# The attention's mask made by ScalarE for the next 125 destinations, and counts loaded as 128 rows

## The chip, the cores and the metric

The kernel runs on one core of one Trainium2 chip. The metric is device time of one execution in microseconds (us), as the median of several runs. Engines are called TensorE (PE, with PEld for its weight loads), VectorE (DVE), ScalarE (ACT), POOL (GpSimd) and SyncE (SP), which issues most of the DMAs.

## The reference

Two graph layers over 3125 nodes of 128 features and 100000 edges (`src`, `dst`, sorted by `dst`), each with a residual and a layer norm. The first is a message-passing layer of two steps. The second, where the change lies, is an attention over each node's incoming edges:

```python
q, k, v = feature @ Wq + bq, feature @ Wk + bk, feature @ Wv + bv
s = jnp.sum(q[dst] * k[src], axis=-1)
m = jax.ops.segment_max(s, dst, num_segments=n)
e = jnp.exp(s - m[dst])
denom = jax.ops.segment_sum(e, dst, num_segments=n)
w = e / denom[dst]
agg = jax.ops.segment_sum(w[:, None] * v[src], dst, num_segments=n)
deg = jax.ops.segment_sum(jnp.ones_like(s), dst, num_segments=n)
v_out = jnp.where(deg[:, None] > 0, agg, v)
return jax.nn.relu(v_out @ Wl + bl)
```

## The kernel before

**Message passing** (to about 2280 us). Edges go in 98 groups of 8 x 128. POOL gathers source rows by indirect DMA, TensorE spreads, sums and transposes, and besides a matrix of edge counts is built: `C_tab[d, s]` says how often the edge from s to d occurs. It lies in DRAM as 3136 x 3136 fp32 (`C_rows`, one row of 12.5 KB for each destination).

**Preparation of the attention** (about 2280 to 2330 us). VectorE adds the residual (`sum_chunk`, L1008) in chunks of 500 nodes, TensorE centres and transposes (L1302, L1313), ScalarE copies, then queries, values and a shift for each destination are made (L1323, L1331, and 50 one-column matmuls at L1343).

**Attention** (`NB` = 25 blocks of `BLK` = 125 destinations). It is dense: every block's scores against all 3136 source columns (`NC`) are made, those without an edge are hidden by a mask, and exponents are multiplied by the counts. For block b:

- SyncE: `load_counts(b)` (L450) brings 125 rows of `C_rows` to `cnt[:, b % 2]`. Two buffers; the load of b + 2 is issued once the multiply of b is done (semaphore `s_mul`).
- POOL: makes the mask of b (L589): 0 where a count is above 0, `BIG / 2` where it is 0, as bf16 in `mask[:, b % 2]`, in two instructions, 896 and 2240 columns wide. The loop over b is all that POOL does in this stage; it runs as soon as the counts are there and the mask's buffer is free.
- TensorE: `scores` (L1354), 7 pieces of 448 columns, in pairs that share two PSUM banks (`PAIRSC`: four pairs, the last with one piece). Each is two fp32 matmul records in the trace.
- VectorE: `lowest` (L1065) for each pair adds the mask, keeps the sum in `score` and takes the row minimum; `bias` (L1075, L1078) makes the exponent's bias.
- ScalarE: `exponents` (L713) in three parts, 1000, 1000 and 1136 columns.
- VectorE: `multiply` (L1086) by the counts, the same three parts.
- TensorE: `turn` (L1368) transposes four source groups of 125 into one bank, ScalarE's `back` (L719) copies the bank to `turned`, TensorE's `gather_values` (L1379) multiplies it with the values. Seven rounds j (`TURNS`).
- VectorE: `finish_rows` (L1097 to L1114) and `finish_stats` (L1120) for the block's 125 rows; after blocks 8, 16, 22 and 24 (`FLUSH`) ScalarE takes a square root (L733), which needs another table, VectorE normalises the rows so far (L1127, L1134), and SyncE stores them (L460).

The work is a pipeline of one block ahead, written out by hand in each engine's order. TensorE's order sets the pace: in each round j of block b, `turn(b, j)`, then `gather_values(b, j - 1)`, then up to two pieces of `scores(b + 1)`, so that the scores of the next block are made in rounds 0 to 3. VectorE's order is the four `lowest` of b + 1, its `bias`, its three `multiply`, then the finishing steps of b. ScalarE's order is the copies of rounds 0 to 4, exponent 0 of b + 1, copy 5, exponent 1, copy 6, exponent 2. A bank of scores is reused after the minimum over it (`s_min`), and a step of ScalarE or TensorE waits only for what it reads or overwrites.

"Step from one block to the next" in this document is the time from `turn(b, 0)` to `turn(b + 1, 0)`, or between two other transposes one block apart.

Of the kernel before, what the change touches and what calls it, by code (L numbers as in the profile page):

```python
# [6 lines left out]
ALU, ACT, AX = mybir.AluOpType, mybir.ActivationFunctionType, mybir.AxisListType  # L7

P = 128
# [10 lines left out]
SLOTS = 4  # L20
TILES = NG * TG
BIG = 3.0e38
EPS = 1e-5


# [2 lines left out]
NC = HI * LO  # L28
# [6 lines left out]
BLK = 125  # L35
NB = N // BLK
SC = 448
PAIRSC = ((0, 2), (2, 2), (4, 2), (6, 1))
# [5 lines left out]
def build(nc, x, idx, dst_pm, dst_gm, src_pm, w, out):  # L44
# [7 lines left out]
    C_rows = C_tab.rearrange("(d h) n -> d (h n)", h=HI)  # L52

    with ExitStack() as ctx:
        def sb(name, shape, dt=F32):
            return ctx.enter_context(nc.sbuf_tensor(name, shape, dt))
# [4 lines left out]
        def sem(name):  # L61
            return ctx.enter_context(nc.semaphore(name))

        def sems(name, *dims):
            if not dims:
                return sem(name)
            return [sems(f"{name}_{k}", *dims[1:]) for k in range(dims[0])]
# [8 lines left out]
        centre = sb("centre", [P, P])  # L76
        unused = sb("unused", [P, 1])
        eps_c = sb("eps_c", [P, 1])
        dst0 = sb("dst0", [P, TILES])
        dst_rel = sb("dst_rel", [P, TILES])  # L80
        rowsI = sb("rowsI", [NG, TG * P], I32)
# [53 lines left out]
        def col(k):  # L135
            return cols[:, k:k + 1]
# [19 lines left out]
        def part(size):  # L156
            nonlocal at
            at += size
            return arena[:, at - size:at]
# [11 lines left out]
        t1 = part(2 * 500).rearrange("p (u n) -> p u n", u=2)  # L171

        at = 0
        cnt = part(2 * NC)[0:BLK, :].rearrange("p (u n) -> p u n", u=2)
        mask = part(NC).bitcast(BF16)[0:BLK, :].rearrange("p (u n) -> p u n", u=2)
        score = part(2 * NC)[0:BLK, :].rearrange("p (u n) -> p u n", u=2)
        turned = part(N)[0:BLK, :]
# [46 lines left out]
        def rows_ps(c):  # L224
# [34 lines left out]
        cnt_ld, mask_done = sems("cnt_ld", 2), sem("mask_done")  # L259
        s_ps, s_min, s_row, s_bias, s_exp, s_mul = (sem(n) for n in (  # L260
            "s_ps", "s_min", "s_row", "s_bias", "s_exp", "s_mul"))
# [63 lines left out]
        def _(sp):  # L325
# [121 lines left out]
                sp.nop(nofuse=True)  # L447

            def load_counts(b):
                sp.dma_start(cnt[:, b % 2, :], C_rows[b * BLK:(b + 1) * BLK, :]).then_inc(cnt_ld[b % 2], 16)  # L450

            load_counts(0)
            load_counts(1)

            def store_rows(f):
# [7 lines left out]
            for b in range(NB):  # L463
                if b + 2 < NB:
                    sp.wait_ge(s_mul, len(EXP_PARTS) * (b + 1))
                    sp.nop(nofuse=True)
                    load_counts(b + 2)
                if b - 2 in FLUSH:
                    store_rows(FLUSH.index(b - 2))
# [7 lines left out]
        def _(pool):  # L477
            gp = nc.gpsimd
# [100 lines left out]
                with pool.Fori(0, R) as r:  # L579
                    gather(l * R + r)  # L580

            for b in range(NB):
                pool.wait_ge(cnt_ld[b % 2], 16 * (b // 2 + 1))
                pool.nop(nofuse=True)
                if b >= 2:
                    pool.wait_ge(s_min, 4 * (b - 1))
                    pool.nop(nofuse=True)
                for c0, c1 in ((0, 2 * SC), (2 * SC, NC)):
                    gp.tensor_scalar(mask[:, b % 2, c0:c1], cnt[:, b % 2, c0:c1], 0.0, BIG / 2,  # L589
                                     ALU.is_equal, ALU.mult).then_inc(mask_done, 1)  # L590

        @block.scalar
        def _(act):
            for k, first in enumerate(GROUPS4):
# [96 lines left out]
            for c, first, m in CHUNKS5:  # L691
# [3 lines left out]
                if c > 0:  # L695
# [4 lines left out]
                                         bias=col(BQK)).then_inc(n_qT, 1)  # L700
# [4 lines left out]
                                 bias=col(BQK)).then_inc(n_qT, 1)  # L705

            def exponents(b, k):
                if k == 0:
                    act.wait_ge(s_bias, b + 1)
                    act.nop(nofuse=True)  # L710
                c0, c1 = EXP_PARTS[k]
                piece = score[:, b % 2, c0:c1]
                nc.scalar.activation(piece, piece, ACT.Exp, scale=-1.0, bias=ebias[:, b % 2:b % 2 + 1]).then_inc(s_exp, 1)  # L713

            def back(b, j):
                m = min(500, N - 500 * j)
                act.wait_ge(p_turned, TURNS * b + j + 1)
                act.nop(nofuse=True)
                nc.scalar.copy(turned[:, 500 * j:500 * j + m], full[4 + (TURNS * b + j) % 2][0:BLK, 0:m]).then_inc(p_back, 1)  # L719

            for k in range(len(EXP_PARTS)):
                exponents(0, k)
            for b in range(NB):
                for j in range(TURNS):
                    back(b, j)
                    if b + 1 < NB and j >= TURNS - len(EXP_PARTS):
                        exponents(b + 1, j - (TURNS - len(EXP_PARTS)))
                for f, end in enumerate(FLUSH):
                    if b == end + 1 or (b == NB - 1 and end == b):
                        lo = 0 if f == 0 else FLUSH[f - 1] + 1  # L730
                        act.wait_ge(f_done, 2 * (end + 1))
                        act.nop(nofuse=True)
                        nc.scalar.activation(ystd[:, lo:end + 1], moments[:, lo:end + 1, 1], ACT.Sqrt,  # L733
                                             bias=eps_c[0:BLK, :]).then_inc(f_std, 1)

        @block.vector
        def _(v):
            v_ = nc.vector
# [20 lines left out]

            v_.memset(xN[:, FULL:NT, :], 0.0).then_inc(const_done, 1)  # L760
            v_.memset(ones16[:, :], 1.0)
            v_.memset(eps_c[:, :], EPS).then_inc(const_done, 1)
            for one in added[0] + added[1] + hot_used + [count_copied]:
                v.sem_inc(one, 1)
# [238 lines left out]
            def sum_chunk(c):  # L1003
                _, first, m = CHUNKS5[c]
                if c >= 2:
                    v.wait_ge(n_rows, c - 1)
                    v.nop(nofuse=True)
                v_.tensor_tensor(t1[:, c % 2, 0:m], hT[:, first:first + m], xT[:, first:first + m], ALU.add  # L1008
                                 ).then_inc(n_y, 1)
# [44 lines left out]

            def lowest(b, i):
                j, n = PAIRSC[i]
                if i < 2:
                    v.wait_ge(mask_done, 2 * b + i + 1)
                    v.nop(nofuse=True)
                v.wait_ge(s_ps, 4 * b + i + 1)  # L1060
                v.nop(nofuse=True)
                k = 2 * (i % 2)
                here = psum[0:BLK, k * 512:(k + 2) * 512].rearrange("p (a n) -> p a n", a=2)[:, 0:n, 0:SC]
                place = slice(j * SC, (j + n) * SC)
                v_.tensor_tensor_reduce(out=score[:, b % 2, place].rearrange("p (a n) -> p a n", a=n), in0=here,  # L1065
                                        in1=mask[:, b % 2, place].rearrange("p (a n) -> p a n", a=n), scale=1.0,
                                        scalar=BIG, op0=ALU.add, op1=ALU.min, accum_out=wmin[:, b % 2, i:i + 1]
                                        ).then_inc(s_min, 1)
# [68 lines left out]
            for i in range(4):  # L1137
                lowest(0, i)
# [291 lines left out]
```

## Time and profile before

| | |
|---|---|
| median of 3 runs | 2901.27 us (2899.4 to 2901.62) |
| the profiled execution | 2907.19 us, of which the span of instructions is 2905.4 us |
| message passing and its tables | to about 2280 us |
| preparation and block 0's scores | 2280 to 2342.8 us |
| 24 steps from block to block | 2342.8 to 2886.2 us, 543.4 us |
| behind the last step | 2886.2 to 2905.4 us, 19.2 us |
| busy over the span | PE 68%, DVE 72%, ACT 34%, POOL 65% |
| POOL's mask instructions (L589) | 50, 279.5 us in all, mean 5603 ns |

Start times count from the start of the span. A row of the trace's order of time gives start, length, engine, line, operation, what is written and read, shapes and how many instructions are taken together; in brackets stands how long the engine was idle before it and what ended that. `arena` is one large buffer that holds, in this stage, counts, mask, scores, `turned` and more.

### The profile page before, as it was taken

The numbers are of one execution on the slowest core, as the hardware profiler recorded it, in microseconds if no ns is written. First come the engines' busy times: TensorE is split into PE (matmuls) and PEld (weight loads), VectorE is DVE, ScalarE is ACT, GpSimd is POOL, SyncE is SP. The second block draws the span as 40 slices with busy tenths as digits, with TensorE's granted clock in tenths as the row PEclk, the third lists the DMA queues.
The fourth block names the chain that finished last, engine by engine and source line by source line (L and its number), as shares of the span: only waits on it lengthen the run. The fifth ranks groups of instructions, "written<-read, shape, count | busy, mean of one in ns | idle before, by whom it ended". The sixth has DMA issues, their size and how long they took to land.

```text
span 2905.4 us, 51480 instructions
## 1 busy us (share of the span) xinstructions
PE 1963.4 (68%) x9382; PEld 1205.6 (41%) x9382; DVE 2105.1 (72%) x7954; ACT 996.7 (34%) x2818; POOL 1899.8 (65%) x1661
## 2 busy tenths in 40 slices
PE   3566667676766767567667677676665777767666
PEld 1233344343334334234334343343433555555555
DVE  4677777777777776577777777777777556677776
ACT  1333333333333333333333333333333222333233
POOL 5477777777777775277777777777776334454443
PEclk8777777768677777887776777867778888888888
DMA  2455555555555553455555555555554111111120
GB/s 81 163 154 151 152 152 151 151 150 150 151 150 152 152 151 100 149 151 151 152 151 151 152 151 151 152 152 151 152 152 129 46 53 78 66 73 73 63 89 30
DMA packets 219102, 372.51 MB, mean 128 GB/s; under 512 B 71182, under 2 KB 139634, under 8 KB 215922
## 3 DMA queue, kind: packets, MB, share of 16 engines
q0 software_dynamic: 75264, 205.62, 25.5%
q1 hardware_dynamic: 143783, 166.23, 18.3%
q8 instruction: 26, 0.43, 0.1%
q14 instruction: 29, 0.24, 0.0%
HBM read 313.28 MB, written 58.39 MB: 128 GB/s over the span
## 4 chain that ended last, share of the span: by engine, by line
POOL 32%; issue 28%; DVE 14%; PE 12%; DMA 6%; ACT 4%; SPq 2%; DVEq 1%; POOLq 1%; ACTq 0%
POOL arena L553 32%; PE psum_main L1354 5%; DVE arena L1086 3%; DMA arena<-A_tab,idx_st 3%; DVE arena L1110 2%; DMA idx_st<-in_idx 2%; PE scat L1379 2%; DVE arena L907 2%; PE psum_main L1368 2%; ACT arena L713 1%; DVE kept L1101 1%; ACT arena L648 1%; DVE arena L947 1%; DVE junk L924 1%; DVE hot_d L946 1%
## 5 line engine op out<-in xcount | busy, mean ns | idle before, releaser
L553 POOL DMA_INDIRECT arena<-A_tab,idx_st x1568 | 1563.0, 997 | 553.5 <-issue 453.1
L1230 PE MATMUL scat<-arena,oh 128*42 128x129 f32 x3136 | 670.6, 389 | 73.7 <-ACT arena L648 72.5
L1219 PE MATMUL psum_main<-bwin,oht 126*128 126x256 bf16 x1568 | 320.3, 315 | 581.9 <-DVE arena L907 507.0
L907 DVE TENSOR_TENSOR arena<-arena,psum_main 128x512 f32<-128x512 f32 x784 | 534.9, 682 | 228.8 <-DMA arena<-A_tab,idx_st 228.4
L1230 PEld LDWEIGHTS scat<-arena,oh 128*42 128x42 f32 x3136 | 494.9, 172 | 236.6 <-issue 199.5
L648 ACT ACTIVATE arena<-arena 128x128 f32<-128x128 f32 x1568 | 500.8, 390 | 36.2
L589 POOL TENSOR_SCALAR arena<-arena 125x896 bf16<-125x896 f32 (+1 forms) x50 | 279.5, 5603 | 351.9 <-DMA arena<-C_tab 345.7
L643 ACT ACTIVATE arena<-lg,attb 128x4 f32<-128x4 f32 x392 | 117.9, 301 | 888.2 <-DVE junk L924 888.2
L1219 PEld LDWEIGHTS psum_main<-bwin,oht 126*128 126x128 bf16 x1568 | 111.0, 104 | 735.9 <-DVE arena L907 639.5
L947 DVE TENSOR_SCALAR arena<-iota_c,keys 128x392 bf16<-128x392 bf16 x1176 | 394.1, 335 | 0.0
L924 DVE SCALAR_TENSOR_TENSOR junk<-arena,psum_main 128x128 bf16<-128x128 f32 x1568 | 383.5, 281 | 6.9
L946 DVE TENSOR_SCALAR hot_d<-iota_c,keys 128x128 bf16<-128x128 bf16 x1176 | 313.0, 266 | 28.4 <-DVE keys L940 6.1
L1241 PE MATMUL psum_main<-arena,hot_d 128*128 128x392 bf16 x1176 | 307.8, 413 | 36.4 <-DVE arena L947 34.9
L1354 PE MATMUL psum_main<-hT,arena 128*125 128x448 f32 x350 | 185.0, 655 | 82.4 <-DVE wmin L1065 81.9
L719 ACT COPY arena<-psum_main 125x500 f32<-125x500 f32 (+1 forms) x175 | 92.0, 526 | 370.2 <-PE psum_main L1368 370.2
L1241 PEld LDWEIGHTS psum_main<-arena,hot_d 128*128 128x128 bf16 x1176 | 122.1, 115 | 187.5 <-issue 159.3
L940 DVE TENSOR_TENSOR keys<-arena,key_base 128x12 f32 (+1 forms) x196 | 34.0, 173 | 226.7 <-issue 226.7
L1379 PE MATMUL scat<-xT,arena 125*125 125x129 f32 x1250 | 177.6, 284 | 18.6 <-ACT arena L719 17.1
L1086 DVE TENSOR_TENSOR arena<-arena 125x1000 f32<-125x1000 f32 (+1 forms) x75 | 156.4, 2113 | 42.3 <-ACT arena L713 41.5
L630 ACT COPY ssum<-scat 42x129 f32<-42x129 f32 x196 | 51.1, 261 | 395.0 <-PE scat L1230 395.0
L1065 DVE CUSTOM_DVE_ANT_0 arena<-psum_main,arena 125x896 f32<-125x896 f32 x100 | 96.4, 974 | 107.4 <-PE psum_main L1354 106.4
L1379 PEld LDWEIGHTS scat<-xT,arena 125*125 125x125 f32 x1250 | 159.7, 196 | 26.5 <-issue 26.5
(203 smaller groups left out, 1884.5 us busy)
## 6 DMA issues: line engine op xcount, KB each, us to landing
rel_row<-rel_tab SPq DMA_DIRECT2D x196, 252.0 KB
C_tab<-csb SPq DMA_DIRECT2D x196, 196.0 KB, 2.0
arena<-C_tab SPq DMA_DIRECT2D x25, 1531.2 KB
arena<-A_tab,idx_st POOLq DMA_INDIRECT x1568
bwin<-B_tab SPq DMA_DIRECT2D x588, 21.0 KB
B_tab<-arena SPq DMA_DIRECT2D x52, 192.0 KB, 1.9
A_tab<-arena SPq DMA_DIRECT2D x52, 128.0 KB, 1.7
idx_st<-in_idx SPq DMA_DIRECT2D x196, 4.0 KB
```

Of the source, the lines that this page charges most:

```text
L553: gp.indirect_dma_start(arow[:, u, t, :], None, A_tab, bass.IndirectOffsetOnAxis(ap=idx_st[:, u, t:t + 1], axis=0)).then_inc(gathered[u][t ...
L589: gp.tensor_scalar(mask[:, b % 2, c0:c1], cnt[:, b % 2, c0:c1], 0.0, BIG / 2, ALU.is_equal, ALU.mult).then_inc(mask_done, 1)
L648: ins = nc.scalar.activation(relu[:, u, t, 0:D], pre[:, u, t, 0:D], ACT.Relu, scale=relu[:, u, t, D:D + 1])
L907: v_.tensor_tensor(pre[:, u, 2 * q:2 * q + 2, :], arow[:, u, 2 * q:2 * q + 2, :], bg[q], ALU.add).then_inc(added[u][q], 1)
L924: ins = v_.scalar_tensor_tensor(out=junk[:, t, :], in0=pre[:, u, t, D:2 * D], scalar=0.0, in1=attw_ps, op0=ALU.max, op1=ALU.mult, accum_ou ...
L946: v_.tensor_scalar(hot_d[:, u, t, :], iota_c[:, 0:P], keys[:, u, t, 0:1], None, ALU.is_equal)
L947: ins = v_.tensor_scalar(hot_s[:, u, t, :], iota_c[:, P:P + LO], keys[:, u, t, 1:2], None, ALU.is_equal)
L1219: ins = mm(bank[q][:, place:place + 2 * D], oht[:, u, t * P:(t + 1) * P], bwin[:, u, :], start=True, stop=True)
L1230: ins = mm(scat[u][0:WIN, 0:D + 1], oh[:, u, t, :], relu[:, u, t, :], start=(t == 0), stop=(t == TG - 1))
L1241: ins = mm(count_ps, hot_d[:, u, t, :], hot_s[:, u, t, :], start=False, stop=False)
L1354: ins = mm(full[2 * (i % 2) + j % 2][0:BLK, 0:SC], qT[:, b * BLK:(b + 1) * BLK], hT[:, j * SC:(j + 1) * SC], start=True, stop=True)
L1379: ins = mm(full[6 + b % 2][0:BLK, 0:D + 1], turned[:, k * BLK:(k + 1) * BLK], value[:, k, :], start=(k == 0), stop=(k == NB - 1))
```

## The change

The mask is made by ScalarE with one activation a piece, relu(`HIDE` - `HIDE` x count) with `HIDE` = 1e33, in four pieces that match VectorE's four pairs, and POOL's loop is gone. The pieces of block 0 come ahead of the first exponents; those of b + 1 stand in rounds 0 to 3 of block b, each ahead of that round's copy. The first of a block waits for the counts' load and for the mask's buffer. VectorE waits for each of the four pieces. `load_counts` brings 128 rows in place of 125, into all 128 partitions; the last three are not used.

```diff
--- before.py
+++ after.py
@@ -20,6 +20,7 @@
 SLOTS = 4
 TILES = NG * TG
 BIG = 3.0e38
+HIDE = 1.0e33
 EPS = 1e-5
 
 
@@ -76,6 +77,7 @@
         centre = sb("centre", [P, P])
         unused = sb("unused", [P, 1])
         eps_c = sb("eps_c", [P, 1])
+        big_c = sb("big_c", [P, 1])
         dst0 = sb("dst0", [P, TILES])
         dst_rel = sb("dst_rel", [P, TILES])
         rowsI = sb("rowsI", [NG, TG * P], I32)
@@ -171,7 +173,8 @@
         t1 = part(2 * 500).rearrange("p (u n) -> p u n", u=2)
 
         at = 0
-        cnt = part(2 * NC)[0:BLK, :].rearrange("p (u n) -> p u n", u=2)
+        cnt_rows = part(2 * NC).rearrange("p (u n) -> p u n", u=2)
+        cnt = cnt_rows[0:BLK]
         mask = part(NC).bitcast(BF16)[0:BLK, :].rearrange("p (u n) -> p u n", u=2)
         score = part(2 * NC)[0:BLK, :].rearrange("p (u n) -> p u n", u=2)
         turned = part(N)[0:BLK, :]
@@ -447,7 +450,7 @@
                 sp.nop(nofuse=True)
 
             def load_counts(b):
-                sp.dma_start(cnt[:, b % 2, :], C_rows[b * BLK:(b + 1) * BLK, :]).then_inc(cnt_ld[b % 2], 16)
+                sp.dma_start(cnt_rows[:, b % 2, :], C_rows[b * BLK:b * BLK + P, :]).then_inc(cnt_ld[b % 2], 16)
 
             load_counts(0)
             load_counts(1)
@@ -579,16 +582,6 @@
                 with pool.Fori(0, R) as r:
                     gather(l * R + r)
 
-            for b in range(NB):
-                pool.wait_ge(cnt_ld[b % 2], 16 * (b // 2 + 1))
-                pool.nop(nofuse=True)
-                if b >= 2:
-                    pool.wait_ge(s_min, 4 * (b - 1))
-                    pool.nop(nofuse=True)
-                for c0, c1 in ((0, 2 * SC), (2 * SC, NC)):
-                    gp.tensor_scalar(mask[:, b % 2, c0:c1], cnt[:, b % 2, c0:c1], 0.0, BIG / 2,
-                                     ALU.is_equal, ALU.mult).then_inc(mask_done, 1)
-
         @block.scalar
         def _(act):
             for k, first in enumerate(GROUPS4):
@@ -718,10 +711,26 @@
                 act.nop(nofuse=True)
                 nc.scalar.copy(turned[:, 500 * j:500 * j + m], full[4 + (TURNS * b + j) % 2][0:BLK, 0:m]).then_inc(p_back, 1)
 
+            def hide(b, i):
+                j, n = PAIRSC[i]
+                if i == 0:
+                    act.wait_ge(cnt_ld[b % 2], 16 * (b // 2 + 1))
+                    act.nop(nofuse=True)
+                    if b >= 2:
+                        act.wait_ge(s_min, 4 * (b - 1))
+                        act.nop(nofuse=True)
+                here = slice(j * SC, (j + n) * SC)
+                nc.scalar.activation(mask[:, b % 2, here], cnt[:, b % 2, here], ACT.Relu, scale=-HIDE,
+                                     bias=big_c[0:BLK, :]).then_inc(mask_done, 1)
+
+            for i in range(4):
+                hide(0, i)
             for k in range(len(EXP_PARTS)):
                 exponents(0, k)
             for b in range(NB):
                 for j in range(TURNS):
+                    if b + 1 < NB and j < 4:
+                        hide(b + 1, j)
                     back(b, j)
                     if b + 1 < NB and j >= TURNS - len(EXP_PARTS):
                         exponents(b + 1, j - (TURNS - len(EXP_PARTS)))
@@ -759,6 +768,7 @@
 
             v_.memset(xN[:, FULL:NT, :], 0.0).then_inc(const_done, 1)
             v_.memset(ones16[:, :], 1.0)
+            v_.memset(big_c[:, :], HIDE)
             v_.memset(eps_c[:, :], EPS).then_inc(const_done, 1)
             for one in added[0] + added[1] + hot_used + [count_copied]:
                 v.sem_inc(one, 1)
@@ -1054,9 +1064,8 @@
 
             def lowest(b, i):
                 j, n = PAIRSC[i]
-                if i < 2:
-                    v.wait_ge(mask_done, 2 * b + i + 1)
-                    v.nop(nofuse=True)
+                v.wait_ge(mask_done, 4 * b + i + 1)
+                v.nop(nofuse=True)
                 v.wait_ge(s_ps, 4 * b + i + 1)
                 v.nop(nofuse=True)
                 k = 2 * (i % 2)
```

On ScalarE's queue, at the start of the attention, the kernel before has these rows (`arena<-arena,ebias` is an exponent, `arena<-psum_main` a copy of transposed weights):

```order
L713 ACT_TABLE_LOAD
L713 ACTIVATE arena<-arena,ebias 125x1000 x2
L713 ACTIVATE arena<-arena,ebias 125x1136
L719 COPY arena<-psum_main 125x500 x5
L713 ACTIVATE arena<-arena,ebias 125x1000
L719 COPY arena<-psum_main 125x500
L713 ACTIVATE arena<-arena,ebias 125x1000
L719 COPY arena<-psum_main 125x125
L713 ACTIVATE arena<-arena,ebias 125x1136
```

and the changed kernel these (`arena<-arena,big_c` is a piece of the mask):

```order
L723 ACTIVATE arena<-arena,big_c 125x896 x3
L723 ACTIVATE arena<-arena,big_c 125x448
L706 ACT_TABLE_LOAD
L706 ACTIVATE arena<-arena,ebias 125x1000 x2
L706 ACTIVATE arena<-arena,ebias 125x1136
L723 ACTIVATE arena<-arena,big_c 125x896
L712 COPY arena<-psum_main 125x500
L723 ACTIVATE arena<-arena,big_c 125x896
L712 COPY arena<-psum_main 125x500
L723 ACTIVATE arena<-arena,big_c 125x896
L712 COPY arena<-psum_main 125x500
```

Four activations stand ahead of the first exponents, and in each block one stands ahead of each of the first four copies, where the copies stood alone. ScalarE has nine table loads in either program.

On SyncE's queue, at its end, the loads of counts and the stores of the output stood before as

```order
L450 DMA arena<-C_tab 125x3136 x13
L460 DMA out<-arena 125x9x128
L450 DMA arena<-C_tab 125x3136 x8
L460 DMA out<-arena 125x8x128
L450 DMA arena<-C_tab 125x3136 x4
```

and now as

```order
L453 DMA arena<-C_tab 128x3136 x13
L463 DMA out<-arena 125x9x128
L453 DMA arena<-C_tab 128x3136 x8
L463 DMA out<-arena 125x8x128
L453 DMA arena<-C_tab 128x3136 x4
```

Only the shape differs; the order of loads and stores is the same. TensorE's order does not change.

## Rows read from the trace of the kernel before

**Rows 1.** Windows, 24 steps: start:end, length, busy us (count) by engine, clock, DMA share, GB/s.
```profile
2342.80:2886.20 543.40, 392.88 (x2136) 297.96 (x2137) 382.44 (x516) 168.61 (x247) 257.48 (x46) 0.86 0.18 69
```
**Rows 2.** Waits from 2280 us on: us in total, times, longest.
```profile
PE psum_main L1354 <- DVE wmin L1065: 81.9, 12, 7.0
...
PE psum_main L1368 <- DVE arena L1086: 57.5, 12, 5.9
```
**Rows 3.** Groups by shape from 2280 us on: busy us, mean ns, idle before.
```profile
L1086 DVE TENSOR_TENSOR arena<-arena 125x1000 f32<-125x1000 f32 x50 | 119.6, 2410 | 41.0 <-ACT arena L713 41.0
...
L1110 DVE SCALAR_TENSOR_TENSOR arena<-row,xN 125x128 f32<-125x128 f32 x25 | 64.8, 2592 | 2.6
...
L713 ACT ACTIVATE arena<-arena,ebias 125x1000 f32<-125x1000 f32 x50 | 56.3, 1128 | 9.5 <-DVE ebias L1078 9.3
```
**Rows 4.** Timeline of VectorE and ScalarE in a block without POOL.
```profile
2620.58 0.29 DVE L1110 SCALAR_TENSOR_TENSOR arena<-row,xN 125x128 f32<-125x128 f32 x1
...
2631.46 1.20 DVE L1086 TENSOR_TENSOR arena<-arena 125x1000 f32<-125x1000 f32 x1 [1.32 <-ACT arena L713]
...
2632.89 1.25 ACT L713 ACTIVATE arena<-arena,ebias 125x1136 f32<-125x1136 f32 x1
2634.14 0.57 ACT L719 COPY arena<-psum_main 125x500 f32<-125x500 f32 x1
```
**Rows 5.** Timeline of blocks with POOL at work.
```profile
2570.17 1.17 PE L1368 MATMUL psum_main<-ident,arena 125*125 125x125 f32 x4 [4.84 <-DVE arena L1086]
...
2571.14 3.20 PE L1354 MATMUL psum_main<-hT,arena 128*125 128x448 f32 x4
...
2586.96 11.99 POOL L589 TENSOR_SCALAR arena<-arena 125x896 bf16<-125x896 f32 x2 [17.58 <-DMA arena<-C_tab]
...
2591.49 7.54 DVE L1101 TENSOR_SCALAR kept<-xT,none 125x128 f32<-125x128 f32 x1
...
2605.57 10.94 POOL L589 TENSOR_SCALAR arena<-arena 125x896 bf16<-125x896 f32 x2 [6.62 <-DMA arena<-C_tab]
```
**Rows 6.** Timeline of TensorE in the block of rows 4.
```profile
2620.82 0.60 PE L1368 MATMUL psum_main<-ident,arena 125*125 125x125 f32 x4
...
2633.44 0.61 PE L1368 MATMUL psum_main<-ident,arena 125*125 125x125 f32 x4
2633.89 1.67 PE L1354 MATMUL psum_main<-hT,arena 128*125 128x448 f32 x4
2635.39 0.60 PE L1368 MATMUL psum_main<-ident,arena 125*125 125x125 f32 x4
2635.83 1.05 PE L1379 MATMUL scat<-xT,arena 125*125 125x129 f32 x8
```
**Rows 7.** Timeline of VectorE in the preparation.
```profile
2280.41 3.26 DVE L1008 TENSOR_TENSOR arena<-hT,xT 128x500 f32<-128x500 f32 x2
...
2285.38 0.68 DVE L1008 TENSOR_TENSOR arena<-hT,xT 128x500 f32<-128x500 f32 x1 [1.70 <-PE psum_main L1302]
...
2287.09 7.55 DVE L1008 TENSOR_TENSOR arena<-hT,xT 128x500 f32<-128x500 f32 x1
```
**Rows 8.** Timeline around a block with a normalisation, and the issue of a load.
```profile
2574.12 1.04 PE L1368 MATMUL psum_main<-ident,arena 125*125 125x125 f32 x4
...
2588.93 0.61 PE L1368 MATMUL psum_main<-ident,arena 125*125 125x125 f32 x4
...
2590.88 0.60 PE L1368 MATMUL psum_main<-ident,arena 125*125 125x125 f32 x4
...
2591.32 0.26 SPq L450 DMA_DIRECT2D arena<-C_tab  x1
```
**Rows 9.** DMA from 2573 to 2586 us, one load of counts in flight; queue: packets, MB, share.
```profile
DMA packets 126, 1.58 MB, mean 122 GB/s; under 512 B 0, under 2 KB 0, under 8 KB 0
...
q1 hardware_dynamic: 125, 1.57, 31.5%
```
**Rows 10.** DMA from 10 to 15 us, the kernel's first loads.
```profile
DMA packets 2498, 1.33 MB, mean 265 GB/s; under 512 B 344, under 2 KB 2413, under 8 KB 2498
```

## The prediction

> **What bounds the kernel now.** I read the windows first. The attention's 24 steps from one block of destinations to the next last 543.4 us, 22.64 each, and no engine is full in them: TensorE 72%, VectorE 70%, ScalarE 31%, POOL 47%, the DMA share 0.18 [rows 1]. So something waits. The list of waits names it: TensorE stood 81.9 us until VectorE's minimum (L1065) and 57.5 us until VectorE's multiply (L1086), 12 times each, so in every second block [rows 2].
>
> VectorE is late because of POOL. In the groups by shape the 1000-wide multiply takes 2410 ns in the mean and L1110 2592 [rows 3]; in a block that POOL leaves alone they take 1.20 and 0.29 us [rows 4]. The long ones end with POOL's mask pieces: L1101 began at 2591.49, took 7.54 and ended at 2599.03; POOL's pair that began at 2586.96 ended at 2598.95 [rows 5]. The excess is 50 x 1.21 + 25 x 2.30 = 118 us, most of the 139 that TensorE waits. There is a second loss: after such a wait, of 4.84 us, four transposes take 1.17 us and four score matmuls 3.20 [rows 5], against 0.60 and 1.67 elsewhere [rows 6]. The granted clock, 0.86 over the blocks [rows 1], says the same: after the long wait TensorE works for a while at 1.2 GHz instead of 2.4.
>
> **The undisturbed block.** The trace holds such blocks already. The transposes of the second four source groups began at 2620.82 and, one block on, at 2635.39 [rows 6]: 14.57 us, with full-speed durations and no POOL piece over VectorE's long steps. I take 14.58.
>
> **Part 1, the 50 POOL instructions go.** With them go the stretched VectorE steps and the slow clock behind them: 24 steps from 22.64 to 14.58 are 193.4 us. What is late next is the loop itself: last score matmul, its minimum, the bias, the first exponent (1.13) and multiply (1.20) [rows 3, 4], then the next block's transposes, with TensorE busy beside nearly all of it.
> The first two masks now hit VectorE before the attention: the two L1008 sums at 2280.41 take 3.26 us and the one at 2287.09 takes 7.55, against 0.68 for one alone [rows 7]. VectorE loses 1.9 + 6.9 there; since TensorE's products behind them must still be made and may become the limit, I credit 8.1, between nothing and 8.8.
>
> **Part 2, ScalarE makes the masks**, three pieces of 896 columns and one of 448 a block. Nearest are its own exponents: 1000 elements 1128 ns [rows 3], 1136 in 1.25 us [rows 4], so some 0.88 ns an element and 0.25 fixed: 1.04 for the wide pieces, 0.65 for the last, 3.8 us a block. No row shows ScalarE making bf16 from SBUF; the far bound is POOL's mean over its pieces, 5.5 us (11 us for a pair [rows 5]), and I take ScalarE's rate because it is the same engine and count. ScalarE works 168.6 us in the 24 steps, 7.0 each [rows 1], and comes to 11 of 14.58: not the bound. But its queue keeps order, and each mask piece stands ahead of a copy that TensorE waits for. The tightest is the first: the last exponent began at 2632.89 and ended at 2634.14, the copy ran at once [rows 4], and TensorE wanted it at 2635.83 [rows 6]. With 1.04 put between, the copy ends at 2635.75, and the semaphore still has to pass: late by 0.1, so 2.4 us over all. The next three pieces fall ahead of copies for which ScalarE now waits, since it works 7 us of every 14.58; they cost nothing. Were a piece to take 2 us, that cover would be gone for the first, and each block would lose 1 us more. VectorE waits for the masks four times a block in place of two, but the first is ready 0.70 + 1.04 = 1.7 us after the block's transposes begin, when VectorE is still at its last multiply and has its finishing steps to make. The four pieces ahead of block 0 stand where TensorE has 50 one-column matmuls to make: nothing, at most their own 3.8 us. The order shows no table load more than before.
>
> Three blocks carry a normalisation, with a change of ScalarE's table and VectorE's scaling of up to nine blocks. One such measured 2590.88 - 2574.12 = 16.76 [rows 8], 2.2 over 14.58. Its square root and table load now also stand ahead of a mask and a copy, so the extra lies between 2.2 and twice that; I take 2.8, near the measured one, 8.4 in all.
>
> **Part 3, 128 rows a load.** This becomes the gate: ScalarE must not meet its first mask before the counts are there, with its copies queued behind it. Loads are issued 2.4 us after a block's transposes begin (2591.32 against 2588.93) [rows 8], and POOL began on this one at 2605.57 [rows 5], 14.25 us after the issue. ScalarE will want it 0.70 us after the next block's transposes begin (2634.14 against 2633.44 [rows 4, 6]), so 14.58 + 0.70 - 2.4 = 12.9 us after the issue. At 14.25 it would be late. In flight, such a load kept 31.5% of the 16 DMA engines, which is five of them, at 122 GB/s [rows 9]: 12.9 us for its 1.57 MB, and 1.4 around it. The loads at the kernel's start, over 128 rows, keep all 16 busy at 265 GB/s [rows 10]. So if 128 rows spread over 16 engines, the 1.61 MB need between 4.1 us (122 x 16/5 = 390 GB/s) and 6.1 us (at 265), 5.5 to 7.5 from issue to mask: hidden with 5 us to spare. The three extra rows are 2.4% more bytes and cost nothing; without this cover they would cost 0.3 us a block.
> The Trainium skill, "DMA: Bandwidth & Descriptors", section "Why a DMA increments its semaphore by 16 and not by 1", says that a transfer runs on the largest number of engines, up to 16, that divides its slowest dimension: 5 for 125 rows, 16 for 128. The trace agrees on the 5 with its 31.5%; no run yet shows the same load at 128. By the rule the sum is the one below; without it, it is rival A's.
>
> **Sum**, against the profiled execution's own 2907.19 us (span 2905.4): -8.1 (start) - 193.4 (24 steps) + 2.4 (first copy) + 8.4 (normalisation) = -190.7, so 2716.5. The 19.2 us behind the last step have no POOL work in them and stay. The median of the runs lies 5.9 us under the profiled execution, so **2711** for the runs. A measurement of this kernel can tell some 0.2% (6 us) from no change.
>
> **Rivals.**
> *A, the loads stay slow.* If 128 rows ride five engines too, ScalarE waits for the counts and the block becomes issue-to-mask + 2.4 - 0.7: 14.25 + 1.7 = 15.95, with the extra rows 16.25, so 24 x 1.4 to 1.7 more: 2744 to 2751. For it: the load of now, at five. Against it: rows 10. Chance 0.09.
> *B, TensorE's clock still falls in each block.* Small gaps remain where a copy or multiply is awaited. If the first stretch of every block stays at 1.2 GHz it takes 3.95 us (2570.17 to 2574.12 [rows 5, 8]) in place of 1.95 (2633.44 to 2635.39 [rows 6]), and the second may lose as much: 24 x 2 to 4, 2759 to 2807, say 2781. Against it: the block of rows 6 has such gaps and kept its durations. Chance 0.06.
> *C, slower than before.* The same for good: TensorE at 1.2 GHz through all blocks. 14.58 less the exponent and multiply, 12.25, would double: 26.8 a block, 24 x 4.2 - 8 = 93 over 2901, so 2994. It decides from a block of 23.0 us (22.64 + 8.1/24). Every undisturbed block speaks against it. Chance 0.01.
> *D, nothing changes.* ScalarE's queue would have to hold TensorE as long as VectorE did, 8 us a block, which takes pieces of 3 us, near POOL's; its own rows are a third of that. 2901, chance 0.02.
>
> **How the numbers follow.** My forecast has 0.82. Its own range is 2697 (no extra at the normalisations, and 5 us less elsewhere) to 2735 (the start's gain halved, the masks' pieces dearer by 0.8 us a block). With A the range is 2697 to 2751; B, C and D, 0.09, stay outside, and the rest of the 2 in 10 is error within the forecast. Faster by over 0.2%: forecast, A and B, 0.97; within: D, 0.02; slower: C, 0.01.
>
> **What would show it.** L1086 at 1.2 us and L1110 at 0.29 in every block; blocks evenly some 14.7 us apart; a granted clock near 1 over the blocks; mask pieces near 1.04 us, with no idle time of ScalarE put down to the counts; a DMA share near 1 for 4 to 6 us a load. A wait of ScalarE for the counts would show A; score matmuls of 3.2 us for four would show B; copies that TensorE awaits for over 0.3 us more would show dearer masks, and the sum too low.

## The result, and the profile after

The changed kernel takes 2709.05 us in the median (2708.84 to 2709.39, 4 runs) against 2901.44 before: a ratio of 0.9337 (95% interval 0.9321 to 0.9353), 192.4 us less. The forecast was 2711, within 2697 to 2751.

The profiled execution has a span of 2707.3 us. The window of its 24 steps, to be held against [rows 1] (the same columns):

```profile
2325.07:2688.07 363.00, 342.75 (x2137) 268.67 (x2137) 234.82 (x516) 244.66 (x343) 0.00 (x0) 0.99 0.30 106
```

543.4 us have become 363.0. TensorE's busy time fell from 392.9 to 342.8, at the same instructions: that is the clock, now granted at 0.99 in place of 0.86. Its idle time fell from 150.5 to 20.3. So of the 180.4 us saved, 50 are clock and 130 are waits that are gone. The changed kernel's waits from 2280 us on (us in total, times, longest) show what is left of [rows 2]:

```profile
PE scat L1388 <- ACT arena L712: 19.3, 27, 2.0
...
PE psum_main L1377 <- DVE arena L1095: 5.5, 1, 5.5
...
PE psum_main L1363 <- DVE wmin L1074: 1.4, 2, 0.8
```

The wait for VectorE's minimum is down from 81.9 to 1.4 us, that for the multiply from 57.5 to 5.5, once, at the first block. The groups by shape of the changed kernel, from 2280 us on, answer to [rows 3] (busy us, mean ns, idle before):

```profile
L723 ACT ACTIVATE arena<-arena,big_c 125x896 bf16<-125x896 f32 x75 | 78.2, 1046 | 0.0
L1095 DVE TENSOR_TENSOR arena<-arena 125x1000 f32<-125x1000 f32 x50 | 59.9, 1200 | 43.9 <-ACT arena L706 43.9
...
L1119 DVE SCALAR_TENSOR_TENSOR arena<-row,xN 125x128 f32<-125x128 f32 x25 | 7.4, 294 | 2.6
```

The multiply takes 1200 ns in the mean in place of 2410, L1119 (L1110 before) 294 in place of 2592, and a mask piece costs ScalarE 1046 ns. One of its blocks in the timeline, to be held against [rows 4, 6]:

```profile
2506.83 0.61 PE L1377 MATMUL psum_main<-ident,arena 125*125 125x125 f32 x4
...
2507.43 1.03 ACT L723 ACTIVATE arena<-arena,big_c 125x896 bf16<-125x896 f32 x1
2508.36 0.57 ACT L712 COPY arena<-psum_main 125x500 f32<-125x500 f32 x1
...
2509.22 1.08 PE L1388 MATMUL scat<-xT,arena 125*125 125x129 f32 x8
...
2521.44 0.61 PE L1377 MATMUL psum_main<-ident,arena 125*125 125x125 f32 x4
```

The step is 2521.44 - 2506.83 = 14.61 us. The copy ends at 2508.93, and the value matmuls that need it begin at 2509.22, 2.39 us after the block's first transposes, which is what it was in the block of [rows 6]. Of the 24 steps, 20 average 14.64. The other four are the first (17.07, with TensorE still at 1.2 GHz), two with a normalisation (18.38 and 18.53) and the one behind the second of those (16.26).

A load of counts in flight, in the DMA view of 2495 to 2500.6 us, against [rows 9], and the loads in the page's list of issues (median time to landing last):

```profile
DMA packets 145, 1.62 MB, mean 290 GB/s; under 512 B 16, under 2 KB 16, under 8 KB 16
...
q1 hardware_dynamic: 144, 1.61, 78.5%
```

```profile
arena<-C_tab SPq DMA_DIRECT2D x25, 1568.0 KB, 6.5
```

290 GB/s at 78.5% of 16 engines, where it was 122 at 31.5%: the load now spreads over all engines and has landed 6.5 us after its issue. No idle time of ScalarE is put down to the counts.

### The profile page after: what moved, and what is told of

The parts are those of the page before. It is cut to its first block, busy times and chain, and to the rows that moved or that the text cites. A ratio compares the mean times of both kernels' runs of the same rounds, so it can differ in the third digit from the quotient of the medians.

```text
span 2707.3 us, 51581 instructions
## 1 busy us (share of the span) xinstructions
PE 1908.5 (70%) x9382; PEld 1167.5 (43%) x9382; DVE 1953.2 (72%) x7955; ACT 1076.3 (40%) x2918; POOL 1617.7 (60%) x1611
## 3 DMA queue, kind: packets, MB, share of 16 engines
q1 hardware_dynamic: 144133, 167.17, 20.2%
## 4 chain that ended last, share of the span: by engine, by line
POOL 35%; issue 29%; PE 14%; DVE 9%; DMA 6%; ACT 3%; SPq 1%; DVEq 1%; POOLq 1%; ACTq 0%
POOL arena L556 35%; PE psum_main L1363 5%; PE scat L1388 4%; DMA arena<-A_tab,idx_st 3%; DMA idx_st<-in_idx 2%; DVE arena L917 2%; PE psum_main L1377 2%; DVE arena L957 1%; ACT arena L641 1%; PE psum_main L1212 1%; DVE junk L934 1%; DVE hot_d L956 1%; SPq L330 1%; DVE arena L1074 1%; POOLq L561 1%
## 5 line engine op out<-in xcount | busy, mean ns | idle before, releaser
L956 DVE TENSOR_SCALAR hot_d<-iota_c,keys 128x128 bf16<-128x128 bf16 x1176 | 307.3, 261 | 28.6 <-DVE keys L950 6.2
L1388 PE MATMUL scat<-xT,arena 125*125 125x129 f32 x1250 | 172.8, 278 | 20.8 <-ACT arena L712 19.3
L1388 PEld LDWEIGHTS scat<-xT,arena 125*125 125x125 f32 x1250 | 152.7, 188 | 29.3 <-issue 29.0
L1363 PE MATMUL psum_main<-hT,arena 128*125 128x448 f32 x350 | 153.2, 556 | 2.0 <-DVE wmin L1074 1.4
L1095 DVE TENSOR_TENSOR arena<-arena 125x1000 f32<-125x1000 f32 (+1 forms) x75 | 93.4, 1248 | 46.1 <-ACT arena L706 43.9
L934 DVE DVE_READ_ACCUMULATOR junk<-arena,psum_main 128x1 f32 x1568 | 121.9, 78 | 0.0
```

Of the source, the lines that this page charges most:

```text
L934: ins = v_.scalar_tensor_tensor(out=junk[:, t, :], in0=pre[:, u, t, D:2 * D], scalar=0.0, in1=attw_ps, op0=ALU.max, op1=ALU.mult, accum_ou ...
L956: v_.tensor_scalar(hot_d[:, u, t, :], iota_c[:, 0:P], keys[:, u, t, 0:1], None, ALU.is_equal)
L1363: ins = mm(full[2 * (i % 2) + j % 2][0:BLK, 0:SC], qT[:, b * BLK:(b + 1) * BLK], hT[:, j * SC:(j + 1) * SC], start=True, stop=True)
L1388: ins = mm(full[6 + b % 2][0:BLK, 0:D + 1], turned[:, k * BLK:(k + 1) * BLK], value[:, k, :], start=(k == 0), stop=(k == NB - 1))
```

## The experiments

All ratios are to the kernel before, measured on the same chip. "Steps" is the time of the 24 steps in the profile: 543.4 us before, 363.0 in the changed kernel.

| run | median us | ratio (95% interval) | steps us |
|---|---|---|---|
| e1: 125-row loads | 2722.46 | 0.9384 (0.9368 to 0.9400) | 376.6 |
| e2: only 128-row loads | 2843.6 | 0.9807 (0.9791 to 0.9824) | 490.8 |
| e3: two masks alone | 2706.56 | 0.9334 (0.9319 to 0.9350) | 359.9 |
| e4: POOL beside | 2785.64 | 0.9602 (0.9586 to 0.9618) | 437.1 |
| e5: copy first | 2708.56 | 0.9330 (0.9318 to 0.9343) | 361.0 |
| e6: VectorE's mask | 2722.44 | 0.9383 (0.9370 to 0.9396) | 373.3 |
| e7: short first exponent | 2702.31 | 0.9311 (0.9298 to 0.9324) | 356.3 |
| e8: POOL writes only | 2723.65 | 0.9385 (0.9372 to 0.9398) | 379.6 |
| e9: e7 without roots | 2697.9 | 0.9294 (0.9280 to 0.9308) | 356.1 |
| e10: first piece twice | 2733.44 | 0.9416 (0.9399 to 0.9432) | 384.3 |
| changed kernel again | 2709.87 | 0.9337 (0.9322 to 0.9352) | 363.0 |
| e12: e7, normalisation moved | 2696.72 | 0.9298 (0.9285 to 0.9311) | 352.1 |

**e1, the loads back at 125 rows.**

```diff
-                sp.dma_start(cnt_rows[:, b % 2, :], C_rows[b * BLK:b * BLK + P, :]).then_inc(cnt_ld[b % 2], 16)
+                sp.dma_start(cnt[:, b % 2, :], C_rows[b * BLK:(b + 1) * BLK, :]).then_inc(cnt_ld[b % 2], 16)
```

> The changed kernel with its loads of counts back at 125 rows; ScalarE still makes the masks. Theory (the 128 rows are what keeps ScalarE from waiting): the load takes 14.25 us from issue to mask again, the block becomes 14.25 + 1.7 = 15.95 us instead of 14.61, so 24 x 1.34 = 32 us more than the changed kernel: 2741 us (2735 to 2750), and idle time of ScalarE before the first mask piece, released by the counts' DMA, appears in every block. Rival (the load is hidden either way, all of the gain is POOL's absence): 2709 us, within 3.

Measured 2722.5: 13.4 over the changed kernel. The mechanism is there. In ScalarE's timeline

```profile
2527.54 1.25 ACT L706 ACTIVATE arena<-arena,ebias 125x1136 f32<-125x1136 f32 x1
2530.67 1.04 ACT L723 ACTIVATE arena<-arena,big_c 125x896 bf16<-125x896 f32 x1 [1.88 <-DMA arena<-C_tab]
```

the first piece waits for the counts, and TensorE's step there is 16.60 us. But only 11 pieces waited, and many steps alternate between about 14.6 and 15.5 to 16, 15.69 in the mean against 15.13. The size in my theory was wrong. A block that is late is late behind the issue of the next load, and so gives that load more time: the step is 14.6 + late, and late is 14.25 + 1.7 less the step before. Two steps in a row then average 15.3, not 15.95: an estimate of 24 x 0.67 = 16 us, near the 13.6 by which the steps grew.

**e2, only the loads.** The kernel before, POOL's masks included, with

```diff
-                sp.dma_start(cnt[:, b % 2, :], C_rows[b * BLK:(b + 1) * BLK, :]).then_inc(cnt_ld[b % 2], 16)
+                sp.dma_start(cnt_rows[:, b % 2, :], C_rows[b * BLK:b * BLK + P, :]).then_inc(cnt_ld[b % 2], 16)
```

> The kernel before with only the loads changed to 128 rows; POOL still makes the masks. Theory (POOL's pieces stretch VectorE's steps whenever they run): nearly all stays, since 11 us of POOL a block still lie over VectorE's steps, only the place in the block changes: 2860 to 2905 us, with the 1000-wide multiply still over 2 us in the mean. Rival (the kernel before was slow because POOL waited for late counts, so that its masks came late): most of the gain comes from the load alone, below 2780 us.

Measured 2843.6, 57 us less than before and 16 below the lowest that I expected. POOL's pieces still stretch VectorE, now at the same place in every block, as e2's timeline shows:

```profile
2628.42 10.94 POOL L590 TENSOR_SCALAR arena<-arena 125x896 bf16<-125x896 f32 x2 [9.36 <-DMA arena<-C_tab]
...
2635.06 7.20 DVE L1087 TENSOR_TENSOR arena<-arena 125x1000 f32<-125x1000 f32 x3 [1.32 <-ACT arena L714]
2640.15 1.17 PE L1369 MATMUL psum_main<-ident,arena 125*125 125x125 f32 x4 [2.95 <-DVE arena L1087]
```

POOL's pair ends at 2639.36; VectorE's first multiply is held to about there and TensorE waits. All steps but the last are between 20.2 and 21.6 us. No wait of VectorE for a mask is in the list. So the rival is refuted as the main cause, but the load alone is worth 57 us before and 13 after the masks have moved: with early counts POOL's pair meets VectorE's multiply alone, where it met the multiply in one block and the finishing steps in the next [rows 5].

**e4 and e8, POOL at work beside the changed kernel, for nobody.** In e4, for each block, ahead of which POOL waits for the counts' load as before:

```diff
+                for k, (c0, c1) in enumerate(((0, 2 * SC), (2 * SC, 2 * SC + 2048))):
...
+                    gp.tensor_scalar(oht[0:BLK, :, :].rearrange("p u n -> p (u n)")[:, 0:c1 - c0], own_in[:, c0:c1], 0.0,
+                                     BIG / 2, ALU.is_equal, ALU.mult).then_inc(own, 1)
```

> The changed kernel with POOL made to do mask-like work that nobody waits for: for each block, once the counts have landed, two tensor_scalar instructions of 896 and 2048 columns from a buffer of its own into an unused one. Theory (VectorE and POOL hinder each other, no dependency needed): VectorE's multiplies and finishing steps are stretched again to the ends of POOL's pieces, TensorE's clock falls again, 2830 to 2900 us. Rival (the old time came from waiting for POOL's masks): 2709 us, within 5, with the multiply at 1.20 us.

e8 has in its place

```diff
+                for k in range(4):
...
+                    gp.memset(own_in, 0.0).then_inc(own, 1)
```

> As the run with POOL at work beside, but POOL only writes: four memsets of 3136 fp32 columns (2.7 us each) a block into a buffer of its own, that nobody waits for. If any POOL access to its own memory hinders VectorE: 2770 to 2800 us as in that run. If what hinders is POOL's reading: 2709 us within 5, with the multiply at 1.20 us.

e4 took 2785.6: 76.6 us more than the changed kernel, without a dependency, so POOL's mere activity costs it. TensorE waits 46.1 us for the multiply, and its granted clock is 0.92 over the steps. The theory holds in kind, though the price is 44 us below my lowest. Its group of multiplies, by shape:

```profile
L1111 DVE TENSOR_TENSOR arena<-arena 125x1000 f32<-125x1000 f32 x50 | 124.2, 2517 | 38.1 <-ACT arena L722 38.1
```

and one block of its timeline:

```profile
2615.96 7.08 POOL L598 TENSOR_SCALAR oht<-arena 125x2048 bf16<-125x2048 f32 x1 [0.15 <-POOL oht L598]
...
2621.75 0.67 PE L1393 MATMUL psum_main<-ident,arena 125*125 125x125 f32 x4 [2.65 <-DVE arena L1111]
```

POOL's piece ends at 2623.04, and TensorE goes on 1.29 us before that. In e2 it went on 0.79 us behind POOL's end (2640.15 against 2639.36). By the single records, all 23 long multiplies of e2 end 0.54 us after POOL's second piece, and all 22 of e4 end 1.54 us before it. These 2.08 us a block are most of what e4 costs less than e2.

e8 took 2723.7, 14.6 more than the changed kernel, and falls between its two cases. The multiply is untouched, and another step is not:

```profile
L1110 DVE TENSOR_TENSOR arena<-arena 125x1000 f32<-125x1000 f32 x50 | 59.9, 1200 | 44.0 <-ACT arena L721 44.0
...
L1125 DVE TENSOR_SCALAR kept<-xT,none 125x128 f32<-125x128 f32 x25 | 29.3, 1170 | 2.7
```

These are e8's groups by shape. With POOL only writing, the two-input multiply keeps its 1.20 us, though 46 of 48 multiplies in the steps ran while POOL wrote, and the one-input L1125 goes from 286 to 1170 ns in the mean. The minima behind it come later: TensorE waits 13.5 us for them, 1.4 in the changed kernel.

**e3 and e10, what ScalarE's pieces cost.** e3 makes masks for blocks 0 and 1 alone and reuses them, so it leaves out 92 of 100 pieces:

```diff
-                    if b + 1 < NB and j < 4:
+                    if b + 1 < 2 and j < 4:
```

> The changed kernel, but ScalarE makes masks for blocks 0 and 1 alone; later blocks reuse those two, so this leaves out 92 of the 100 mask pieces, and VectorE waits for the counts itself. It prices what ScalarE's pieces cost on the path. Theory (hidden, about 0.03 to 0.1 us a block, and about 1.4 us at each of the two normalisations): 2703 to 2707 us. Rival (the in-order queue costs more than the trace shows): below 2700 us.

e10 makes the first piece twice, once into an unused buffer:

```diff
+                if i == 0:
+                    nc.scalar.activation(oht[0:BLK, 0, 0:n * SC], cnt[:, b % 2, here], ACT.Relu, scale=-HIDE,
+                                         bias=big_c[0:BLK, :])
```

> The changed kernel with the first mask piece of each block made twice (once into an unused buffer). Theory (ScalarE's order puts it straight ahead of a copy with about nothing to spare): the first piece costs 2.08 us in place of 1.04, each block loses 1.0 us, 24 us in all, 2733 us, and TensorE's idle time before the value matmuls (L1388), released by ScalarE's copy, rises from 19 to about 43 us. Rival (ScalarE has 4 us to spare in a block, so one more microsecond is hidden): 2709 us within 4.

e3: 2706.6, with plain steps of 14.58 us. The 92 pieces, about 88 us of ScalarE's time, cost 2.5 us by the medians, whose intervals overlap, and 3.1 by the steps; 1.7 of these are the one step behind the second normalisation, 16.26 in the changed kernel and 14.58 here. e10: 2733.4, as forecast, its plain steps 15.54, and TensorE's idle time for the copy 37.1 us in place of 19.3. So ScalarE's 4 us to spare in a block don't help the first piece: its place in the queue decides, and there is nothing to spare there.

**e5, copies ahead of the pieces.**

```diff
-                    if b + 1 < NB and j < 4:
-                        hide(b + 1, j)
                     back(b, j)
+                    if b + 1 < NB and j < 4:
+                        hide(b + 1, j)
```

> The changed kernel with each mask piece behind its round's copy instead of ahead of it. Theory (the piece ahead delays the copy by 0.03 us in a plain block and by about 1.4 us at the two blocks with a square root): 2709 less 0.7 less up to 2.8, so 2705.5 to 2708.5 us. Rival (VectorE's minima are then late for their masks, since each comes 0.6 us later): 2710 to 2715 us, with idle time of VectorE released by ScalarE's mask pieces.

2708.6, not to be told from the changed kernel. Its plain steps are 14.58, and the two long ones stay (18.4 and 18.5). So a mask piece between the square root and its copy isn't what makes them long; e3, without any piece there, has 18.4 and 18.2.

**e6, the masks on VectorE**, each piece just ahead of its minimum:

```diff
+                v_.tensor_scalar(mask[:, b % 2, own], cnt[:, b % 2, own], 0.0, BIG / 2, ALU.is_equal, ALU.mult
+                                 ).then_inc(mask_done, 1)
```

> The changed kernel with the masks made by VectorE, each piece just ahead of its minimum, in place of ScalarE. VectorE has one input here; the rows price 896 columns only from both sides, 0.5 us (a quarter of a nanosecond a column over 0.25) to 1.2 us (the multiply's rate, two inputs). Theory (VectorE works 9.8 us of 14.6 and has waits of 1 to 1.7 us ahead of the minima, so 1.7 to 4.2 us a block are mostly covered): 2707 to 2725 us. Rival (the pieces stand between the multiply, the finishing steps and the first minimum, and TensorE soon waits for a bank): over 2740 us.

2722.4, within my range and 13.4 more than with ScalarE, though each wide piece is shorter: 623 ns in e6's groups (L1055) against ScalarE's 1046. The Trainium skill, "ScalarE: Activation LUTs", section "Rules for kernel authors", says to put relu and the like on VectorE, which is faster per element. The rows agree on the element and the kernel doesn't follow. VectorE's queue becomes the path: its last minimum of a plain block ends 11.00 us behind the block's first transposes, 10.66 in the changed kernel, and most steps become 14.95 us. The long ones are 20.8 and 20.6, with waits of TensorE for a minimum of 2.3 and 2.1.

**e7, e9 and e12, the rest of the path.** e7 is e5 with

```diff
-EXP_PARTS = ((0, 1000), (1000, 2000), (2000, NC))
+EXP_PARTS = ((0, 500), (500, 1750), (1750, NC))
```

> The changed kernel with the copies ahead of the mask pieces and the exponents in parts of 500, 1250 and 1386 columns in place of 1000, 1000 and 1136. The first exponent and multiply, on the path from a block's last score to the next block's transposes, halve. Theory (TensorE waits 0.50 us a block for the copy that stands behind the first exponent, 19.3 us over all, and nothing else is late): 0.3 to 0.5 us a block, 2695 to 2701 us. Rival (the longer second part delays the last copy by as much, so that TensorE waits there instead): 2706 to 2712 us.

2702.3, 0.0026 in the ratio under the changed kernel; the intervals still touch, but the plain steps are clear: 14.37 in place of 14.61 (14.58 in e5). That is 0.24 a step, less than I expected, since TensorE was already busy for 14.05 us of a plain step in the changed kernel.

e9 leaves out ScalarE's square roots on top of e7 and normalises by the reciprocal of the variance, in VectorE's `flush`:

```diff
-                v_.reciprocal(yinv[:, lo:hi], ystd[:, lo:hi]).then_inc(f_inv, 1)
+                v_.reciprocal(yinv[:, lo:hi], moments[:, lo:hi, 1]).then_inc(f_inv, 1)
```

> The kernel with a short first exponent, with ScalarE's four square roots left out (the output is normalised by the reciprocal of the variance in place of its root), so that ScalarE needs no other table within the attention. Theory (the two long steps of 18.4 and 18.5 us, and the half-speed stretch behind one of them, come from the table loads and the square root in ScalarE's queue, with VectorE's scaling of nine blocks a smaller part): both fall to 16 us or less, 5 to 9 us in all, 2694 to 2698 us. Rival (VectorE's scaling ahead of its finishing steps is what holds them): at most 2 us less, 2700 to 2703 us.

The median fell by 4.4 us to 2697.9. That lies in the theory's range, and the intervals of e7 and e9 overlap. But the steps don't bear the theory out: they sum to 356.1 us against 356.3, and both long ones stay, 18.5 and 18.7. In the profiled executions the stretch behind the last step is 2 us shorter, and the rest lies ahead of the steps. The timeline of a long step in e9:

```profile
2593.78 2.15 DVE L1136 TENSOR_SCALAR arena<-arena,moments,yinv 125x128 f32<-125x128 f32 x8 [0.18 <-DVE yinv L1129]
...
2599.69 3.30 PE L1356 MATMUL psum_main<-hT,arena 128*125 128x448 f32 x4 [2.56 <-DVE wmin L1067]
```

VectorE scales eight blocks, only then finishes its rows and makes the next minimum; TensorE waits 2.56 us for that bank, and its clock falls behind the wait (3.30 us for four). So the rival's cause alone is enough for a long step. It isn't what the changed kernel waits for most. There, in the first long step,

```profile
2477.77 1.12 PE L1388 MATMUL scat<-xT,arena 125*125 125x129 f32 x8 [1.41 <-ACT arena L712]
...
2490.72 1.64 PE L1388 MATMUL scat<-xT,arena 125*125 125x129 f32 x10 [1.78 <-ACT arena L712]
```

TensorE waits 1.41 us for a copy that stands behind a table load, the square root and a mask piece, and 1.78, against 0.50 in a plain step, for one that stands behind the exponent's table load (1.28). For a minimum it waits 0.65 between them. In e5, with the piece behind the copy, the three are 0.48, 1.78 and 1.57: the sum stays. Each cause hides the other: with the square root gone, the scaling holds the step as long. e12 moves the root, the table's return and the scaling into other places of both engines.

```diff
+                    if j == 1 and b - 1 in FLUSH:
+                        root(FLUSH.index(b - 1))
+                        nc.scalar.activation(unused[:, :], eps_c[:, :], ACT.Exp)
...
                         lowest(b + 1, i)
+                        if b - 1 in FLUSH and i in (1, 2):
+                            if i == 1:
+                                invert(FLUSH.index(b - 1))
+                            scale(FLUSH.index(b - 1), 5 * (i - 1), 5)
...
-                for f, end in enumerate(FLUSH):
-                    if b == end + 1:
-                        flush(f)
```

> The kernel with a short first exponent, and the normalisation moved inside its block: ScalarE's square root goes behind the second mask piece, followed by a one-column exponent that brings the exponent's table back there, and VectorE's scaling goes behind the second and third minimum, where VectorE waits for scores anyway. Theory (of the 18.4 and 18.5 us of the long steps, 2.6 to 4 us are TensorE waiting for a bank because the scaling stands ahead of VectorE's finishing steps, and 1.3 is the table load ahead of the first exponent): both steps fall to about 14.8 us and the half-speed stretch goes, 7 to 9 us less than with the short exponent alone, 2693 to 2696 us. Rival (the table loads now delay copies that TensorE waits for, or the scaling delays the last minimum): 2698 to 2703 us.

2696.7 us and a ratio of 0.9298, the lowest of those that keep the whole computation; its interval is clear of the changed kernel's 0.9322 and overlaps e7's. That is just above my range. The long steps are 15.98 and 15.72 us, not 14.8. In the first, VectorE's third minimum waits 0.70 us for its mask piece, which stands behind the two table loads, and TensorE later waits 1.10 for a copy: the rival holds in part. The last of the 24 steps, 14.37 in e7, becomes 15.22, since the third normalisation, which stood behind it, now lies in it. The steps sum to 352.1 us, 4.2 under e7.

The changed kernel again, as a base:

> The changed kernel itself, on the same chip as the two others, as their base: 2709 us within 3, a ratio of 0.9337 to the kernel before.

It repeated: 2709.9, ratio 0.9337.

## Why the prediction was right, step by step

- **What bounds it** held. TensorE waited for VectorE, and VectorE was held while POOL worked; e4 brings 77 us of the loss back without any dependency. The trace's own undisturbed block (14.57, taken as 14.58) was the right measure: plain steps are 14.61.
- **Part 1, the steps**: -193.4 + 2.4 + 8.4 = -182.6 forecast, -180.4 measured. The clock, which I had named as second loss, is 50 of it.
- **Part 1, the start** was mis-sized: -8.1 forecast, -13.8 measured (from the first residual sum to the first transposes, 62.4 us before and 48.6 after). I had taken TensorE's products at their old length as the limit. In the changed kernel's timeline they are shorter:

```profile
2277.35 3.15 PE L1311 MATMUL psum_main<-centre,arena 128*125 128x128 f32 x24 [1.78 <-DVE arena L1018]
```

24 of them in 3.15 us, at 2.4 GHz, where 24 took 5.45 before. The waits ahead of them, 3.77 and 6.10 us before, are 1.78 at most. TensorE's busy time in the stretch fell from 43.3 to 36.5 us, the granted clock rose from 0.74 to 0.88. I had counted the clock in the blocks and forgotten it here.
- **Part 2**: pieces of 1046 and 670 ns against 1040 and 650. The first copy costs 0.03 us a block (14.61 against 14.58 in e3 and e5), not 0.1; e10 shows that there was no more to spare.
- **Normalisation**: 8.4 forecast for three blocks. The 24 steps hold two, with 3.8 and 3.9, and 1.7 for the slower clock behind one of them: 9.3. The third stands behind the last step, in the 19.2 us that both kernels have. So the sum came near by luck. The mask piece that I had put in the way adds nothing to the first long step (e3, e5). In the changed kernel TensorE waits mostly for copies behind the table loads, but to remove these and the square root alone gains nothing in the steps (e9), as VectorE's scaling is as late.
- **Part 3** held for the changed kernel: 6.5 us to landing, hidden. The rule of the Trainium skill, "DMA: Bandwidth & Descriptors", section "Why a DMA increments its semaphore by 16 and not by 1", by which I had set rival A apart, is now seen from both sides: five engines at 125 rows (31.5%), all at 128 (78.5% over a window with its start and end in it).
- **Rival A's price** was wrong by more than twice: e1 costs 13.4 us, not 33 to 40, for the reason given there. B, C and D did not occur: the clock was 0.99.
- The sum of the parts against the profile is -194.2 (-180.4 - 13.8, the tail unchanged at 19.2) with 3.9 more because message passing ended earlier in that execution. The medians give -192.4. The forecast was -190.7: the start was 5.7 too small and the steps 2.2 too large, so part of the nearness is that errors had opposite signs.

What is open: why e4 costs 58 us less than e2 with nearly the same POOL work. POOL starts at about the same place in both, 8.8 and 9.0 us behind a block's first transposes in the median. A usual step is 20.5 us in e2 and 18.0 in e4; 2.08 of that is the earlier end of the hold, shown above, and about 0.5 is left for the narrower second piece. One block of e4 escapes altogether (14.6 us). Why POOL lets VectorE go earlier in e4, where it reads and writes other buffers, no run shows.

## What to carry to other kernels

Look for blocks that happen to run undisturbed: their period, taken between two equal instructions, forecasts the repaired pipeline (here 14.58 us for 14.61). An engine off the critical path can cost more by being busy than by being late; POOL's 11 us a block did, and with it went TensorE's clock. On the engine that takes over, the place in its queue counts, not its share of idle time; and a delay that comes behind the issue of the next transfer gives that transfer more time, so that lateness cost less than half of the straight sum here (13.4 us of 32).

## What the runs showed of the hardware that I had not expected

- What POOL does decides which VectorE steps it holds. With POOL reading and writing SBUF (tensor_scalar), the two-input multiply is held: 2517 ns for 1200 in e4. So is the one-input L1101 in the kernel before (1383 ns in the mean for 286). With POOL only writing (memset, 2.7 us each), it isn't (1200), while the one-input fp32 tensor_scalar L1125 is (1170 ns for 286), in e8. The Trainium skill, "GPSIMD Engine Reference", section "1. Specifications", says that POOL's SBUF interfaces are shared with VectorE and names contention with VectorE instructions that have two SBUF inputs or run in a 2-port perf mode. e4 agrees for the two-input kind; e8 shows that it does not follow when POOL only writes.
- The minimum (L1065), which reads scores from PSUM and the mask from SBUF, was not held by POOL's work: 1091 ns in the mean in the kernel before, 1090 after. In e2, 24 of the 72 wide ones in the steps ran mostly beside POOL, at 1092 ns.
- The hold is tied to POOL's instruction: it ends at a fixed distance from the recorded end of POOL's piece, 0.54 us behind it in e2 and 1.54 before it in e4, however long the multiply had been held (3.96 to 7.20 us and 1.91 to 5.32).
- One DMA of 128 rows of 12.5 KB reached 290 GB/s over its 5.6 us, against 122 with 125 rows.
